# A two-layer block on one core: new order of ScalarE and GpSimd work, one fp32 step in each block, and moved TensorE instructions

## What was changed

On ScalarE, `x1_high` is split: its second activation becomes `x1_scaled` and runs one step later (from block 1 on), and `xs_high` moves from steps 10 to 13 to steps 9, 11, 12 and 14. On GpSimd the order of sums and low parts is new from block 1 on. The recurrent product is wholly in fp32 in step 3 of each block from block 3 on, and in the whole last block. TensorE's wait for the seed of the next step moves, in most steps, from the head of the recurrent product to before the fifth pass of the step ahead of it. The order of the xw passes changes, and 28 short matmuls on a zeroed tile are added near the start.

```diff
@@ -42,7 +42,10 @@
 PAIRED = 3
+PLAIN = 3
 H_UP = 15
 WH_MIN = 2.0 ** -40
 EXPONENT = 0x7F800000
@@ -219,6 +222,8 @@
         WX_AT = [0, 1, 2, 4]
+        XS_AT = [[10, 11, 12, 13], [9, 11, 12, 14]]
         LATE_AT = [6, 7, 8, 10]
         def after(eng, semaphore, count):
@@ -276,9 +281,27 @@
         def h_last(t):
             return z[t % 2][:, 256:256 + PC * B]
+        def paired(n):
+            return PAIRED <= n < NB - 1
+        def whole(n, t):
+            return not paired(n) or t == PLAIN
         def split_at(n, t):
-            return STEPS * n + t - (STEPS * PAIRED - 1)
+            steps = STEPS * n + t - (STEPS * PAIRED - 1)
+            return steps - (steps + STEPS - 1 - PLAIN) // STEPS
+        def split(n, t):
+            steps = STEPS * n + t - (STEPS * PAIRED - 1)
+            return 0 <= steps < STEPS * (NB - 1 - PAIRED) and steps % STEPS != PLAIN
+        def seed_ahead(n, t):
+            return paired(n) and t not in LONE_SEEDS
+        LONE_SEEDS = [4, 5, 6, 7, 8]
         block = ctx.enter_context(nc.Block())
@@ -379,7 +402,7 @@
                     after(act, o_summed, NQ * (n - 1) + t // QT + 1)
                 row = 128 * (t % QT)
                 for at in range(0, 128, PW):
-                    if n < PAIRED:
+                    if not paired(n):
                         nc.scalar.activation(h_rows(t // QT)[:, row + at:row + at + PW], z[t % 2][:, at:at + PW],
                                              ACT.Tanh).then_inc(h_done, 1)
                     else:
@@ -413,11 +436,13 @@
                 if c == 0:
                     act.wait_ge(xw_done, NC * m)
                     act.wait_ge(x1_up_done, m)
-                up = x1_up[:, m % 2:m % 2 + 1]
-                nc.scalar.activation(x1_hi[:, c], cols(x1_t[:, m % 2, c]), ACT.Copy, scale=up).then_inc(x1_hi_done, 1)
-
+                nc.scalar.activation(x1_hi[:, c], cols(x1_t[:, m % 2, c]), ACT.Copy,
+                                     scale=x1_up[:, m % 2:m % 2 + 1]).then_inc(x1_hi_done, 1)
+            def x1_scaled(m, c):
                 after(act, x1_lo_done, NC * (m - 1) + c - 1)
-                nc.scalar.activation(x1_s[:, c % 2], cols(x1_t[:, m % 2, c]), ACT.Copy, scale=up).then_inc(x1_s_done, 1)
+                nc.scalar.activation(x1_s[:, c % 2], cols(x1_t[:, m % 2, c]), ACT.Copy,
+                                     scale=x1_up[:, m % 2:m % 2 + 1]).then_inc(x1_s_done, 1)
             def add_bias(m, c):
                 act.wait_ge(xw_done, NC * m + c + 1)
@@ -429,7 +454,7 @@
                 size, held = size_of(m), x_block(m)
                 if c == 0:
                     act.wait_ge(xw_down_done, held)
-                biased = bias_s if m >= PAIRED else bias_t
+                biased = bias_s if paired(m) else bias_t
                 nc.scalar.activation(xwb_t[:, c % 2, 0:size], xw_ps[c % 3][:, 0:size], ACT.Identity, bias=biased[:, c, 0:1],
                                      scale=xw_down[:, held % 2:held % 2 + 1]).then_inc(xwb_done, 1)
@@ -437,18 +462,22 @@
                 ahead, nxt = n + 2, n + 1
                 for t in range(STEPS):
                     tanh(n, t)
-                    if split_at(n, t) >= 0 and (n, t) != (NB - 1, STEPS - 1):
+                    if split(n, t):
                         h_high(n, t)
+                    if n == PAIRED - 1 and t < NC:
+                        scaled_wh(t)
                     if n == PAIRED - 1 and t < PC:
-                        scaled_wh(t)
                         high_wh(t)
                     if live(nxt) and t in (1, 3, 5, 7):
                         x1_high(nxt, t // 2)
+                    if live(nxt) and t in ((1, 3, 5, 7) if n == 0 else (2, 4, 6, 8)):
+                        x1_scaled(nxt, (t - 1) // 2)
                     if n == 0 and t in WX_AT:
                         high_w(2, wx_sb, wx_hi, WX_AT.index(t), wx_hi_done)
                         scaled_wx(WX_AT.index(t))
-                    if live(ahead) and t in (10, 11, 12, 13):
-                        xs_high(ahead, t - 10)
+                    if live(ahead) and t in XS_AT[n > 0]:
+                        xs_high(ahead, XS_AT[n > 0].index(t))
                     if live(nxt) and t in (10, 11, 12, 13):
                         add_bias(nxt, t - 10)
                     if n == NB - 1 and t in LATE_AT:
@@ -524,28 +553,55 @@
                 ahead, nxt = n + 2, n + 1
                 if live(n - 1):
                     sum_out(n - 1, 3)
-                for c in range(NC):
-                    if live(nxt):
+                if n == 0:
+                    for c in range(NC):
                         sum_x1(nxt, c)
-                        if n == 0 and c in (0, 3):
+                        if c in (0, 3):
                             w_low(wx_hi, wx_lo, c, wx_hi_done, wx_lo_done)
-                        if n == 0 and c == 0:
+                        if c == 0:
                             w_low(wx_hi, wx_lo, 1, wx_hi_done, wx_lo_done)
                         x1_low(nxt, c)
-                    if n == 0 and c == 1:
-                        w_low(wx_hi, wx_lo, 2, wx_hi_done, wx_lo_done)
-                sum_out(n, 0)
-                sum_out(n, 1)
-                if live(ahead):
+                        if c == 1:
+                            w_low(wx_hi, wx_lo, 2, wx_hi_done, wx_lo_done)
+                    sum_out(n, 0)
+                    sum_out(n, 1)
                     scale_x(ahead, 0)
                     scale_x(ahead, 1)
                     xs_low(ahead, 0)
                     scale_x(ahead, 2)
                     xs_low(ahead, 1)
                     scale_x(ahead, 3)
+                    sum_out(n, 2)
+                    xs_low(ahead, 2)
+                    xs_low(ahead, 3)
+                    return
+                if live(nxt):
+                    sum_x1(nxt, 0)
+                    sum_x1(nxt, 1)
+                    x1_low(nxt, 0)
+                    sum_out(n, 0)
+                    sum_x1(nxt, 2)
+                    x1_low(nxt, 1)
+                    sum_x1(nxt, 3)
+                    x1_low(nxt, 2)
+                else:
+                    sum_out(n, 0)
+                if live(ahead):
+                    scale_x(ahead, 0)
+                if live(nxt):
+                    x1_low(nxt, 3)
+                if live(ahead):
+                    scale_x(ahead, 1)
+                    xs_low(ahead, 0)
+                    scale_x(ahead, 2)
+                sum_out(n, 1)
+                if live(ahead):
+                    xs_low(ahead, 1)
+                    scale_x(ahead, 3)
+                    xs_low(ahead, 2)
                 sum_out(n, 2)
                 if live(ahead):
-                    xs_low(ahead, 2)
                     xs_low(ahead, 3)
             for c in range(NC):
@@ -672,7 +728,7 @@
                 after(dve, xwb_done, NC * (m - 1))
                 if m == PAIRED:
                     dve.wait_ge(z_up_step, 4)
-                by = wpz[:, 0:1] if m >= PAIRED else wp[:, 2:3]
+                by = wpz[:, 0:1] if paired(m) else wp[:, 2:3]
                 nc.vector.tensor_scalar(xw_down[:, m % 2:m % 2 + 1], xp[:, :], by, 2.0 ** -(W_UP + X1_UP),
                                         ALU.mult, ALU.mult).then_inc(xw_down_done, 1)
@@ -741,12 +797,12 @@
                         dve.wait_ge(h_done, PARTS * (STEPS * n + t) + part + 1)
                         row = 128 * (t % QT) + PW * part
                         turned = h_t[:, t, PC * part:PC * part + PC].rearrange("p c b -> p (c b)")
-                        if part == PARTS - 1 and split_at(n, t) >= 0:
+                        if part == PARTS - 1 and split(n, t):
                             turned = h_last(t)
                         nc.vector.transpose(turned, h_rows(t // QT)[:, row:row + PW]).then_inc(h_turned, 1)
                     if n >= PAIRED and live(far):
                         max_step(far, t)
-                    if split_at(n, t) >= 0:
+                    if split(n, t):
                         h_low(n, t)
                     if live(nxt) and t in (0, 2, 4, 6):
                         scale_y(nxt, t // 2)
@@ -990,12 +1046,14 @@
                 if half == 1 and k == NC - 1:
                     mm.then_inc(y_done, 1)
-            XW_PARTS = [(0, 0), (0, 1), (1, 0), (1, 1), (0, 2), (1, 2), (2, 0), (2, 1), (0, 3), (1, 3), (2, 2), (2, 3),
+            XW_FIRST = [(0, 0), (0, 1), (1, 0), (1, 1), (0, 2), (1, 2), (2, 0), (2, 1), (0, 3), (1, 3), (2, 2), (2, 3),
+                        (3, 0), (3, 1), (3, 2), (3, 3)]
+            XW_PARTS = [(0, 0), (0, 1), (1, 0), (1, 1), (2, 0), (0, 2), (1, 2), (2, 1), (0, 3), (1, 3), (2, 2), (2, 3),
                         (3, 0), (3, 1), (3, 2), (3, 3)]
             XW_FREE = {0: 0, 1: -2, 2: -1, 3: 1}
             def xw_chunks(m):
-                for c, k in XW_PARTS:
+                for c, k in (XW_PARTS if m > 1 else XW_FIRST):
                     ps, at = xw_ps[c % 3][:, 0:size_of(m)], cols_of(m)
```

(22 more changed lines are left out.)

## The program it belongs to

```python
# x: (32, 512, 512) fp32, cond: (32, 512), weight, Wx, Wh: (512, 512), b: (512,)
ys = y * scale
d = jax.lax.rsqrt(jnp.einsum('bi,io->bo', ys * ys, weight * weight) + EPS)
out = jnp.einsum('bsi,io->bso', Efou * ys[:, None, :], weight) * d[:, None, :]
x = x + out                                       # x1
xw = jnp.einsum('ntd,dh->nth', x, Wx) + b
def step(prev_h, xw_t):
    next_h = jnp.tanh(xw_t + prev_h @ Wh)         # 512 steps, one after the other
    return (next_h, next_h)
_, hs = jax.lax.scan(step, h0, jnp.swapaxes(xw, 0, 1))
x = x + jnp.swapaxes(hs, 0, 1)
```

## Baseline

| | |
|---|---|
| time, median of 3 runs | 1175.09 us (1172.79 to 1184.36) |
| the profiled execution's own time | 1180.55 us |
| its span | 1178.5 us |
| TensorE matmul busy | 1132.4 us (96%), 32984 instructions |
| VectorE busy | 871.9 us (74%) |
| GpSimd busy | 771.5 us (65%) |
| ScalarE busy | 670.4 us (57%) |
| chain that ended last, by engine | TensorE 68%, ScalarE 10%, VectorE 8%, GpSimd 8%, issue 6% |
| mean granted TensorE clock | 0.999 |

### One profiled run, no edit

How to read it: one execution, slowest core, us unless ns; L and a number is a source line. 1 busy time by engine, 2 the same in 40 slices (tenths; PEclk the granted TensorE clock), 3 DMA queues, 4 the chain that set the end, 5 groups by cost and what they waited for, 6 DMA issues and landing times.

```text
span 1178.5 us, 74703 instructions
## 1 busy us (share of the span) xinstructions
PE 1132.4 (96%) x32984; PEld 832.8 (71%) x32984; DVE 871.9 (74%) x3316; ACT 670.4 (57%) x2017; POOL 771.5 (65%) x637
## 2 busy tenths in 40 slices
PE   9999999999999999999999999999999999999986
PEld 5578777777666876767777667766777777667765
DVE  6876677777777777777777777777777777777664
ACT  2544556665655566656666556556566666556653
POOL 1777766677755777656777657777667777557741
PEclk9999999999999999999999999999999999999999
DMA  9422222222222222222222222222222222211111
GB/s 196 80 61 70 62 59 60 69 65 67 62 57 62 58 70 70 60 54 63 64 67 66 58 56 60 69 72 59 57 65 66 68 66 64 57 33 40 40 40 40
DMA packets 148947, 75.16 MB, mean 64 GB/s; under 512 B 15884, under 2 KB 147088, under 8 KB 148624
## 3 DMA queue, kind: packets, MB, share of 16 engines
q1 hardware_dynamic: 147672, 69.16, 25.6%
q10 hardware_dynamic: 952, 1.23, 0.4%
HBM read 36.77 MB, written 33.55 MB: 60 GB/s over the span
## 4 chain that ended last, share of the span: by engine, by line
PE 68%; ACT 10%; DVE 8%; POOL 8%; issue 6%; DVEq 0%; ACTq 0%; POOLq 0%
PE z L1031 27%; PE xw_ps L961 24%; PE y_ps L961 15%; POOL x_t L496 7%; ACT x_s L420 4%; DVE yd L700 4%; ACT x_hi L417 2%; DVE h_t L746 2%; ACT w_sb L386 2%; DVE z L746 1%; ACT h_hi L392 1%; PE xw_ps L1128 1%; DVE h_lo L665 0%; POOL wx_lo L490 0%; POOL x_lo L500 0%
## 5 line engine op out<-in xcount | busy, mean ns | idle before, releaser
L386 ACT ACTIVATE w_sb<-z,z_down 128x64 f32<-128x64 f32 x928 | 237.8, 308 | 235.7 <-PE z L1031 235.3
L1031 PE MATMUL z<-w_sq,h_t 128*32 128x128 f32 x7424 | 309.4, 274 | 13.9 <-DVE h_t L746 10.4
L1031 PEld LDWEIGHTS z<-w_sq,h_t 128*32 128x32 f32 x7424 | 233.6, 109 | 107.9 <-issue 62.9
L746 DVE STREAM_TRANSPOSE h_t<-w_sb 128x64 f32<-128x64 f32 x558 | 130.8, 241 | 218.1 <-ACT w_sb L386 185.3
L496 POOL TENSOR_TENSOR x_t<-yd,x_t 128x512 f32<-128x512 f32 x128 | 164.4, 1285 | 150.5 <-DVE yd L700 150.3
L500 POOL TENSOR_TENSOR x_lo<-x_s,x_hi 128x512 f16<-128x512 f32 x124 | 144.1, 1162 | 180.6 <-ACT x_s L420 180.6
L961 PE MATMUL xw_ps<-x_hi,wx_lo 128*32 128x512 f16 (+2 forms) x2048 | 223.1, 373 | 2.7 <-issue 2.5
L961 PE MATMUL y_ps<-xs_hi,w_hi 128*32 128x512 f16 x2056 | 225.0, 379 | 0.4 <-issue 0.2
L961 PE MATMUL xw_ps<-x_lo,wx_hi 128*32 128x512 f16 (+2 forms) x2048 | 223.4, 372 | 0.4 <-issue 0.2
L961 PE MATMUL xw_ps<-x_hi,wx_hi 128*32 128x512 f16 (+2 forms) x2048 | 222.2, 372 | 0.5 <-issue 0.5
L961 PE MATMUL y_ps<-xs_hi,w_lo 128*32 128x512 f16 x1984 | 218.7, 379 | 0.9 <-issue 0.9
(11 more groups left out here) (106 smaller groups left out, 1900.0 us busy)
## 6 DMA issues: line engine op xcount, KB each, us to landing
out_dram<-o_r SPq DMA_DIRECT2D x508, 64.0 KB, 1.8
x_in<-in_x_dram SPq DMA_DIRECT2D x448, 64.0 KB, 2.2
x_in<-in_x_dram SPq DMA_DIRECT2D x12, 256.0 KB, 6.4
x_in<-in_x_dram SPq DMA_DIRECT2D x8, 128.0 KB, 3.2
w_sb<-in_L_cond_weight_dram ACTq DMA_DIRECT2D x4, 256.0 KB, 6.2
wx_sb<-in_L_cond_Wx_dram SPq DMA_DIRECT2D x4, 256.0 KB, 7.5
wh_sb<-in_L_cond_Wh_dram SPq DMA_DIRECT2D x4, 256.0 KB, 6.2
out_dram<-o_r SPq DMA_DIRECT2D x3, 48.0 KB
```

The costliest lines, as they stand in the source:

```text
L386: nc.scalar.activation(h_rows(t // QT)[:, row + at:row + at + PW], z[t % 2][:, at:at + PW], ACT.Tanh, scale=z_down[:, 0:1]).then_inc(h_don ...
L746: nc.vector.transpose(turned, h_rows(t // QT)[:, row:row + PW]).then_inc(h_turned, 1)
L1031: mm = nc.tensor.matmul(bank[G * j:G * j + G, 0:128], h, w[:, 128 * j:128 * j + 128], start=False, stop=last, skip_group_check=True)
```

## Timing with the edit

Run time went down by 5.2%.

| | before | after |
|---|---|---|
| median of runs | 1179.23 us (1172.79 to 1184.36, 4 runs) | 1117.01 us (1116.46 to 1118.04, 4 runs) |
| span of the profiled execution | 1178.5 us | 1114.4 us |

The ratio is 0.9476, with a 95% interval of 0.9418 to 0.9534. The spread went too: 11.6 us between the fastest and the slowest run before, 1.6 us after.

The account below looks back on a forecast made before the run. Two limits alternated in each block: TensorE's pace and, in the first eight steps, a loop through all engines. The sum was 1175 - 48 (loop) - 5 (second half) + 5 (fp32) + 8 (stalls) = 1135 us, range 1120 to 1158 us.

Parts of the forecast that it names:

- The loop through the engines: First eight steps of each block: GpSimd, ScalarE, tanh, transposes and VectorE set the pace; moving the scaled copy saves 48 us.
- second half: Later steps of each 16-step block: two of four with two long ScalarE instructions go, 0.1 us each, 5 us saved.
- The stalls: TensorE's issue stalls, 19.1 us in 39 places, partly hidden in the loop's slack; exposed, they add 8 us.
- The slow case of the forecast: Shifted instruction places put a stall of about 0.5 us into every third TensorE step: 170 stalls, 85 us, about 1212 us.
- the places of instructions: Moved places of instructions across the kernel could turn the time either way; given no term.
- The fp32 step: Recurrent product in fp32: a plain step adds 0.11 us, 27 in the middle and 16 in the last block, 5 us.

## Looking back

### Why the prediction was wrong

The forecast was 1135 us with a range of 1120 to 1158 us; the time is 1117.01 us. The direction was right, and the kernel is faster than the range allowed. Of the 64.1 us between the profiled executions, 34.3 us are shorter undisturbed blocks and 25.6 us are waits for instructions that are gone.

**Main cause of the measured outcome.** There are two. The new orders on ScalarE and GpSimd let TensorE set the pace in all steps: by themselves they brought the kernel from 1183.96 to 1159.31 us, a ratio of 0.981. And the wait for the seed, moved away from the head of the recurrent product, took away the waits for instructions: with the new orders and the moved waits alone, without the fp32 step and without the zero products, the kernel took 1116.79 us against 1173.12 us of the kernel before in the same set of runs, a ratio of 0.951 and so the whole gain (0.9476). The two sets of runs differ by 11 us in the kernel before, so ratios are compared; the undisturbed block is 33.33 us in both.

**The loop through the engines.** The forecast was that moving ScalarE's scaled copy behind the next tanh would bring TensorE's 2.07 us to all steps. That held: steps 0, 1 and 3 to 10 take 2.04 to 2.07 us after the change. The size was too large. It gave all four pairs of steps 0.40 us, read from one pair of 4.54 us; in an undisturbed block before, the four pairs from step 1 on took 4.39, 4.37, 4.55 and 4.53 us: the steps 1 to 8 sum to 17.84 us against 8 * 2.07 = 16.56 us, so 1.28 us and not 1.6 us. With the orders alone an undisturbed block went from 34.70 to 33.33 us, 1.37 us a block or 37 us over 27 blocks, where the forecast had 53 us over 30 for loop and second half together. The second half was sized too small: 5 us over 30 blocks are 0.17 us a block, and with the orders alone steps 9 to 15 went from 14.80 to 14.47 us. Blocks 1 and 2, which the forecast counted in, gained nothing (34.74 and 34.69 us before, 35.07 and 34.66 us after). Part of the rest is a new excess: step 2 takes 2.33 us with the orders alone, since the short sum for the block's scale waits there for VectorE, which the slack of the loop used to cover.

**The stalls, the step that failed.** The forecast took the 19.1 us of issue stalls as a cost that would stay and even grow by 8 us as the slack went, and gave the moved instructions no term. Half of that was right: with the orders alone the time in gaps grew from 25.6 to 40.0 us, by 14.4 us. But the diff had more in it, and in blocks 3 to 29 the gaps fell to 0.2 us. The term should have been about -26 us and not +8 us. The slow case of the forecast, a stall in every third step of a TensorE without slack and 1212 us, did not come: TensorE has 0.3 us of such waits in its products with h, in one place.

**What removed them.** The forecast thought of the places of instructions alone, which could turn the stalls either way, and had no word on the moved wait. Without the zero products the kernel took 1116.55 us, with 64 instead of 28 it took 1119.03 us, and both had no gaps in the middle blocks; their places do not matter. The fp32 step does not remove the gaps by itself either: with the fp32 step and the zero products, but the seed waits back at the head, it took 1137.00 us, with 17.4 us of gaps. The moved wait does: added to the new orders it took the ratio to the kernel before from 0.981 (0.9752 to 0.9869) to 0.951 (0.9463 to 0.9557), and the gaps from 40.0 to 0.4 us. In the kernel before, the head of each recurrent product waited for two semaphores, of which one was a separate instruction. Its TensorE records have 621 separate semaphore instructions, those of the changed kernel 314, those of the kernel with the new orders and all moved waits 174. In the records, the fetch of the next 256 instructions starts with TensorE some 113 instructions (the median) ahead of the boundary where a gap follows, and 175 ahead in the changed kernel.

**How the separate wait delays the fetch** was not tested by itself. The likely way is that TensorE's front end, the part that takes up instructions in their order, stands at a separate wait, while an instruction that carries its wait lets the next ones be taken up. The trace of the kernel before shows where it stands: the separate instruction is the wait for the transposed h, and 454 of 463 such records start 0.04 us behind the end of a transpose, and in 439 of them the recurrent product's first weight load starts 0.08 to 0.22 us later. So once a step the front end is hardly ahead of the engine. The fetches keep a distance from it too: of 233 fetches from 150 us on, 216 start 0.8 us or more after the last separate wait, 75 of them between 1.0 and 1.2 us after it. The Trainium skill, "Perfetto Trace Analysis", section "Tensor Engine Instruction (MATMUL, LD_WEIGHTS)", has an instruction pushed into a wait queue first, and only then is the sequencer ready for the next; the longer lead of the fetches with moved waits agrees with that, and does not prove it. Whether a separate wait that is already fulfilled, at another place, would do the same harm stays open. The moved waits also bring two steps from 258 to 256 instructions, so that the boundaries drift more slowly through the places of a step; they still passed through all of them with one gap among 217, but the count was not changed by itself. Open too is why the gaps are fewer with the fp32 step and the zero products when the waits stand at the head (17.4 us against 40.0 us), and why the gaps of the kernel before come in clusters of blocks.

**The fp32 step.** The forecast had 0.11 us for each, 5 us in all. In the middle blocks this was right: the undisturbed block is 33.43 us with it and 33.33 us without, 0.10 us. In the last block it was wrong in sign: 26.79 us in fp32 against 27.88 us with the split product, as the step there waits for h and not for TensorE.

### What to carry to other kernels

Where TensorE runs a long stream of short instructions, look for gaps that lie 256 instructions apart and are put down to issue; here they were waits for instructions, and slack elsewhere hid part of them until another fix exposed them (25.6 us before, 40.0 us with the new orders). Where an instruction waits for two semaphores, look which wait became an instruction of its own, and put the one that is fulfilled early anyway on an instruction some way ahead, here two passes of 0.22 us, so that the late one rides on the instruction that needs it. Two parts of one change that look like decoration (padding, counts) can be tested away: without the zero products the kernel took 1116.55 us, and without both 1116.79 us, against 1117.01 us.

### What the runs showed of the hardware that was not expected

- At 60 boundaries of 256 TensorE instructions the next matmul started 0.34 to 1.24 us after the one before it; such gaps cost 25.6 us in the kernel before and 40.0 us with the orders alone, in an engine that was 96% busy.
- Its amount varies from run to run: kernels with these gaps spread over 6.7 us (orders alone, 4 runs), 10.3 us (seed waits back, 4 runs) and 16.4 us (before, 7 runs in one set), those without over 0.7 to 2.4 us (2 to 4 runs each).
- Boundaries at the same places of a step, matmuls 39 to 42, had 3 gaps among 11 in the kernel with the seed waits at the head and none among 216 with them moved.
- Of two waits at the head of a product, the one for the transposed h became an instruction of its own, and its record starts 0.04 us behind the end of the transpose (454 of 463).
